# Products of the first feature buffer as three float32r passes, in a decoder block of two attentions and an MLP

## The diff under test

The q1, k1, v1, k2 and v2 products take operands of two float32r parts (high, and the rest low) and sum three products: high by high, low weight by high feature, high weight by low feature. ScalarE writes the high part of the turned buffer, VectorE the low one. Layer-norm 1's gain goes into the weights and its bias into the bias of q, k, v, at the start; weights are first loaded into the place of the probabilities. To make room, the ring of probabilities holds six heads (and PV stands at beats 3 and 5 of a group instead of 4 and 7), the rest of a q or k split has one half instead of two, and the gelu temporaries have two places instead of three.

```diff
-PV_AT, ON_AT, MT_AFTER = {4: (0, 1), 7: (2, 3)}, 10, 2
+PV_AT, ON_AT, MT_AFTER = {3: (0, 1), 5: (2, 3)}, 10, 2
+RING = 3
+def probs_slot(at, head):
+    return (at.n * NH // 2 + head // 2) % RING * 2 + head % 2
...
-        rest = {s: sb(f"rest_{s}", [P, HC, T]) for s in "qk"}
-        gelu_temp = [normed[:].rearrange("p t h -> p (t h)").rearrange("p (c t) -> p c t", t=T), rest["q"][:], rest["k"][:]]
-        gelu_temp.append(gelu_temp[0])
+        rests = sb("rests", [P, HC, T])
+        rest = {"q": rests[:, 0, :], "k": rests[:, 1, :]}
+        gelu_temp = [normed[:].rearrange("p t h -> p (t h)").rearrange("p (c t) -> p c t", t=T), rests[:]] * 2
...
+            if name in low_turned:
+                return low_turned[name], b * HC + part + 1
...
+            for part in range(2 * HC):
+                for c in range(HC):
+                    pe.matmul(pv_out[:, part:part + 1], qkv_raw[:, c, part * P:(part + 1) * P], ln1_b(c),
+                              start=(c == 0), stop=(c == HC - 1))
...
+            def split_by_feature(dst, w_hi, w_lo, at, src_hi, src_lo, low_ready, count):
+                some = slice(at, at + P)
+                for c in range(HC):
+                    pe.matmul(dst, w_hi[:, c, some], src_hi[:, c, :], start=(c == 0), stop=False)
+                for c in range(HC):
+                    pe.matmul(dst, w_lo[:, c, some], src_hi[:, c, :], start=False, stop=False)
+                pe.wait_ge(low_ready, count)
+                for c in range(HC):
+                    last = pe.matmul(dst, w_hi[:, c, some], src_lo[:, c, :], start=False, stop=(c == HC - 1))
+                return last
+            def split_by_token(dst, src_hi, src_lo, w_hi, w_lo, at, t, low_ready, count):
+                some, to = slice(t * P, (t + 1) * P), slice(at, at + H)
+                for c in range(HC):
+                    pe.matmul(dst, src_hi[:, c, some], w_hi[:, c, to], start=(c == 0), stop=False)
+                    pe.matmul(dst, src_hi[:, c, some], w_lo[:, c, to], start=False, stop=False)
+                pe.wait_ge(low_ready, count)
+                for c in range(HC):
+                    last = pe.matmul(dst, src_lo[:, c, some], w_hi[:, c, to], start=False, stop=(c == HC - 1))
+                return last
...
-                        last = by_feature(d, qkv_w, (name == "k1") * H + part * P, feat_a)
+                        last = split_by_feature(d, qkv_hi, qkv_lo, (name == "k1") * H + part * P, feat_a_hi, feat_a_lo,
+                                                low_turned["t1"], (b + 1) * HC)
...
+            act.wait_ge(qkv_loaded, 16)
+            for c in range(HC):
+                nc.scalar.activation(qkv_hi[:, c, :], qkv_raw[:, c, :], ACT.Identity, scale=column("ln1_g", c)
+                                     ).then_inc(qkv_hi_made, 1)
...
+                        elif part % GT == GT // 2:
+                            wait(act, pv_done, at.n * NG + g)
...
+                        nc.scalar.copy(feat_a_hi[:, part, :], d).then_inc(turned[name], 1)
...
-                            wait(act, gelu_ready, b * PAIRS + (pair == 3))
+                            wait(act, gelu_ready, b * PAIRS + max(0, pair - 1))
...
+                    elif name in low_turned:
+                        n = b * HC + part + 1
+                        dve.wait_ge(turned[name], n)
+                        nc.vector.tensor_tensor(feat_a_lo[:, part, :], d, feat_a_hi[:, part, :].bitcast(F32), ALU.subtract
+                                                ).then_inc(low_turned[name], 1)
...
-                        wait(dve, lo[name], b * HC)
+                        wait(dve, lo[name], n - 1)
```

More of the change, by code:

```diff
@@ L29 @@
 BF16 = mybir.dt.bfloat16
+F32R = mybir.dt.float32r
 ACT = mybir.ActivationFunctionType
@@ L275, in block_kernel @@
         dense = stack.enter_context(nc.psum_tensor("dense", [P, 2, T], F32))
-        qkv_w = sb("qkv_w", [P, HC, 3 * H])
+        qkv_hi, qkv_lo = sb("qkv_hi", [P, HC, 3 * H], F32R), sb("qkv_lo", [P, HC, 3 * H], F32R)
         proj1_w = sb("proj1_w", [P, HC, H])
         q2_w = sb("q2_w", [P, HC, H])
-        kv2_w = sb("kv2_w", [P, HC, 2 * H])
+        kv2_hi, kv2_lo = sb("kv2_hi", [P, HC, 2 * H], F32R), sb("kv2_lo", [P, HC, 2 * H], F32R)
         proj2_w = sb("proj2_w", [P, HC, H])
@@ L298, in block_kernel @@
         attn_out = sb("attn_out", [P, TB, H])
-        feat_a = sb("feat_a", [P, HC, T])
+        feat_a_hi, feat_a_lo = sb("feat_a_hi", [P, HC, T], F32R), sb("feat_a_lo", [P, HC, T], F32R)
         feat_b = sb("feat_b", [P, HC, T])
@@ L327, in block_kernel @@
         WMAX = sum(widths("cross"))
-        probs = sb("probs", [P, 2 * GH, WMAX])
+        probs = sb("probs", [P, 2 * RING, WMAX])
+        raw = probs[:].rearrange("p h w -> p (h w)")
+        qkv_raw = raw[:, 0:HC * 3 * H].rearrange("p (c n) -> p c n", c=HC)
+        kv2_raw = raw[:, HC * 3 * H:HC * 5 * H].rearrange("p (c n) -> p c n", c=HC)
         o_turn = sb("o_turn", [P, T])
@@ L346, in block_kernel @@
         late_loaded = sem("late_loaded")
+        bias_folded = sem("bias_folded")
+        bias_added = sem("bias_added")
+        qkv_hi_made = sem("qkv_hi_made")
+        qkv_lo_made = sem("qkv_lo_made")
+        kv2_split = sem("kv2_split")
         const_rows_loaded = [sem(f"const_rows_loaded_{turn_}") for turn_ in range(2)]
@@ L368, in block_kernel @@
         turned = {n: sem(f"{n}_turned") for n in ("t1", "tc", "tx", "t2", "ta1", "ta2")}
+        low_turned = {n: sem(f"{n}_low_turned") for n in ("t1", "tc")}
         hi = {n: sem(f"{n}_hi") for n in stack_loaded}
@@ L442, in _ @@
             sp.dma_start(col[:], cols).then_inc(params_loaded, 16)
-            sp.dma_start(qkv_w[:], w_qkv.rearrange("(c p) n -> p c n", p=P)).then_inc(qkv_loaded, 16)
+            sp.dma_start(qkv_raw, w_qkv.rearrange("(c p) n -> p c n", p=P)).then_inc(qkv_loaded, 16)
             sp.dma_start(row[:], rows.partition_broadcast(P)).then_inc(params_loaded, 16)
@@ L448, in load @@
                 for dst, src in weights:
-                    sp.dma_start(dst[:], src.rearrange("(c p) n -> p c n", p=P)).then_inc(loaded, 16)
-            load(weights_loaded, (proj1_w, w_proj1), (kv2_w, w_kv2), (q2_w, w_q2))
+                    sp.dma_start(dst, src.rearrange("(c p) n -> p c n", p=P)).then_inc(loaded, 16)
+            load(weights_loaded, (proj1_w[:], w_proj1), (kv2_raw, w_kv2), (q2_w[:], w_q2))
             def constant_rows(turn_):
@@ L531, in body @@
                         if at.n == 1 and g == 1:
-                            load(late_loaded, (fc_w, w_fc))
+                            load(late_loaded, (fc_w[:], w_fc))
                         if at.n == 1 and g == 2:
-                            load(late_loaded, (proj2_w, w_proj2), (mlp_w, w_mlp))
+                            load(late_loaded, (proj2_w[:], w_proj2), (mlp_w[:], w_mlp))
                     if name == "m":
@@ L545, in _, with ln1_b @@
             pe.wait_ge(qkv_loaded, 16)
+            pe.wait_ge(params_loaded, 3 * 16)
+            def ln1_b(c):
+                return col[:, COLS["ln1_b"][0] + c:COLS["ln1_b"][0] + c + 1]
+            for part in range(2 * HC):
[3 more added lines that the diff above has]
+            for c in range(HC):
+                last = pe.matmul(pv_out[:, H:2 * H], ln1_b(c).to_broadcast([P, P]), qkv_raw[:, c, 2 * H:3 * H],
+                                 start=(c == 0), stop=(c == HC - 1))
+            last.then_inc(bias_folded, 1)
             def turn(dst, src, part, ready=None, before=0):
@@ L639, in body @@
                                              v_ones[at.n % 2][:, part, head * VW:head * VW + 32],
-                                             probs[:, head % (2 * GH), c0:c0 + w],
+                                             probs[:, probs_slot(at, head), c0:c0 + w],
                                              start=(part == 0), stop=(part == TB - 1))
@@ L672, in body @@
                     elif name in ("q1", "k1"):
+                        if name == "q1" and part == 0 and blike == 0:
+                            pe.wait_ge(qkv_hi_made, 2)
+                            pe.wait_ge(qkv_lo_made, 2)
                         pe.wait_ge(turned["t1"], (b + 1) * HC)
-                        last = by_feature(d, qkv_w, (name == "k1") * H + part * P, feat_a)
+                        last = split_by_feature(d, qkv_hi, qkv_lo, (name == "k1") * H + part * P, feat_a_hi, feat_a_lo,
+                                                low_turned["t1"], (b + 1) * HC)
                     elif name == "q2":
@@ L678, in body @@
                     elif name == "k2":
+                        if part == 0 and blike == 0:
+                            pe.wait_ge(kv2_split, 2)
                         pe.wait_ge(turned["tc"], (b + 1) * HC)
-                        last = by_feature(d, kv2_w, part * P, feat_a)
+                        last = split_by_feature(d, kv2_hi, kv2_lo, part * P, feat_a_hi, feat_a_lo,
```

(78 more changed lines are left out.)

## The computation

```python
x = layer_norm(hidden_states, ln1_g, ln1_b)
q, k, v = jnp.split(x @ c_attn_w + c_attn_b, 3, axis=-1)
a = _attn_core(split_heads(q), split_heads(k), split_heads(v), causal_bool=True)
hidden_states = merge_heads(a) @ attn_proj_w + attn_proj_b + residual
residual = hidden_states
x = layer_norm(hidden_states, lnx_g, lnx_b)
q = x @ q_attn_w + q_attn_b
k, v = jnp.split(encoder_hidden_states @ x_kv_w + x_kv_b, 2, axis=-1)
a = _attn_core(split_heads(q), split_heads(k), split_heads(v), extra_bias=scorer_logits, tril_diag2_additive=True)
hidden_states = residual + merge_heads(a) @ x_proj_w + x_proj_b
residual = hidden_states
x = layer_norm(hidden_states, ln2_g, ln2_b)
h = jax.nn.gelu(x @ fc_w + fc_b, approximate=True)
return residual + (h @ mlp_proj_w + mlp_proj_b)
```

## Baseline

| what | before |
|---|---|
| device time, median of 3 (lowest to highest) | 1183.64 us (1183.34 to 1186.01) |
| span of the profiled execution | 1181.9 us |
| TensorE busy, instructions | 1050.8 us (89%), 7104 |
| VectorE / ScalarE / GpSimd busy | 795.3 (67%) / 605.6 (51%) / 447.1 us (38%) |
| TensorE busy in 430 to 580 us, granted clock | 140.85 of 150 us, 1.00 |
| GpSimd's third part of q or k (L1000), x32 | mean 1183 ns |
| VectorE's rest of q (L875), x32 | mean 751 ns |

### Profiler output for the unedited kernel

How to read it: one execution, slowest core, us unless ns; L and a number is a source line. 1 busy time by engine, 2 the same in 40 slices (tenths; PEclk the granted TensorE clock), 3 DMA queues, 4 the chain that set the end, 5 groups by cost and what they waited for, 6 DMA issues and landing times.

```text
span 1181.9 us, 20170 instructions
## 1 busy us (share of the span) xinstructions
PE 1050.8 (89%) x7104; PEld 631.7 (53%) x7104; DVE 795.3 (67%) x1898; ACT 605.6 (51%) x1154; POOL 447.1 (38%) x818
## 2 busy tenths in 40 slices
PE   5677889898899999998899999999899997898877
PEld 2244545464566545674466645674466644564545
DVE  3557657877866877667867777767876777565223
ACT  1135445556654575446654565545654574456422
POOL 5213434535443523435344533435342424224120
PEclk9778989999999999999999999999999999999989
DMA  6893376372344536262254536263253411400000
GB/s 179 102 147 67 90 124 95 54 99 31 60 63 70 72 56 91 38 92 46 53 71 69 73 50 97 38 87 51 47 77 64 61 54 37 60 15 2 9 9 18
DMA packets 58007, 77.28 MB, mean 65 GB/s; under 512 B 11813, under 2 KB 32373, under 8 KB 57846
## 3 DMA queue, kind: packets, MB, share of 16 engines
q1 hardware_dynamic: 57908, 76.00, 41.0%
HBM read 17.45 MB, written 4.19 MB: 18 GB/s over the span
## 4 chain that ended last, share of the span: by engine, by line
PE 61%; DVE 13%; ACT 10%; issue 5%; DMA 5%; SPq 3%; POOL 2%; DVEq 0%; POOLq 0%; ACTq 0%
PE dense L564 17%; PE dense L558 14%; PE pv_out L638 11%; PE scores L624 8%; DVE row_max L842 5%; PE max_scores L604 5%; PE dense L552 3%; DMA k_stack<-parts_k 3%; PE max_scores L607 3%; SPq L523 2%; ACT probs L731 2%; ACT inner L757 2%; DVE rest_k L875 1%; ACT parts_q L753 1%; DVE max_parts L851 1%
## 5 line engine op out<-in xcount | busy, mean ns | idle before, releaser
L731 ACT ACTIVATE probs<-scores 128x512 f32<-128x512 f32 (+3 forms) x768 | 381.0, 530 | 313.9 <-PE scores L624 310.0
L842 DVE TENSOR_REDUCE row_max<-max_scores 128x1 f32<-128x512 f32 (+6 forms) x1024 | 443.9, 481 | 125.3 <-PE max_scores L607 123.6
L1010 POOL TENSOR_SCALAR_AFFINE_SELECT probs<-probs 128x256 f32<-128x256 f32 x512 | 217.9, 444 | 487.1 <-ACT probs L731 486.0
L624 PE MATMUL scores<-q_stack,k_stack 101*128 101x512 bf16 (+6 forms) x1024 | 269.5, 305 | 32.5 <-ACT probs L731 23.2
L604 PE MATMUL max_scores<-k_stack,q_stack 99*128 99x384 bf16 (+5 forms) x768 | 215.3, 281 | 21.8 <-DVE row_max L842 15.4
L607 PE MATMUL max_scores<-k_stack,q_stack 127*128 127x128 bf16 (+2 forms) x1024 | 185.8, 222 | 0.0
L638 PE MATMUL pv_out<-probs,v_ones 128*32 128x512 f32 (+6 forms) x2048 | 167.2, 444 | 0.0
L564 PE MATMUL dense<-mlp_w,inner 128*128 128x256 f32 x512 | 124.0, 389 | 10.0 <-DVE rest_k L875 4.5
L624 PEld LDWEIGHTS scores<-q_stack,k_stack 101*128 101x128 bf16 x1024 | 89.2, 98 | 79.4 <-ACT probs L731 44.4
L607 PEld LDWEIGHTS max_scores<-k_stack,q_stack 127*128 127x128 bf16 x1024 | 92.4, 100 | 69.5 <-issue 37.1
L604 PEld LDWEIGHTS max_scores<-k_stack,q_stack 99*128 99x128 bf16 x768 | 75.9, 99 | 96.7 <-issue 46.3
(11 more groups left out here) (86 smaller groups left out, 1202.3 us busy)
## 6 DMA issues: line engine op xcount, KB each, us to landing
q_stack<-parts_q SPq DMA_DIRECT2D x192, 128.0 KB
k_stack<-parts_k SPq DMA_DIRECT2D x192, 128.0 KB, 6.3
x_in<-in_x SPq DMA_DIRECT2D x8, 512.0 KB, 8.7
x_in<-in_ctx SPq DMA_DIRECT2D x8, 512.0 KB, 9.2
hidden<-in_x SPq DMA_DIRECT2D x8, 512.0 KB, 6.2
out_y<-hidden SPq DMA_DIRECT2D x32, 128.0 KB, 1.7
k_stack<-inner SPq DMA_DIRECT2D x6, 208.0 KB
q_stack<-max_rows SPq DMA_DIRECT2D x64, 8.0 KB
```

The lines of the kernel that those rows point to most:

```text
L624: last = pe.matmul(scores[:, part % EXP_BANKS, c0:c0 + w], keys[0:KALL, head, kb * P:(kb + 1) * P], queries[0:KALL, head, q0:T], start=Tru ...
L731: nc.scalar.activation(probs[:, head % (2 * GH), c0:c0 + w], scores[:, part % EXP_BANKS, 0:w], ACT.Exp, scale=SCALE).then_inc(exp_done, 1)
L842: last = nc.vector.tensor_reduce(row_max[:, g % 2, c:c + 1], max_scores[:, part % MAX_BANKS, c0:c0 + W[q]], AX.X, ALU.max)
L1010: nc.gpsimd.affine_select(out=v, in_=v, compare_op=ALU.is_ge, fill=0.0, base=q0 - kb * P + LAST[at.kind], pattern=[[0, 2], [1, P]], channe ...
```

## Measured

The kernel now needs 5.4% more time.

The changed kernel takes 1248.51 us (median of 4 runs, 1247.0 to 1250.13) against 1184.2 us before: the ratio is 1.054, 95% interval 1.0526 to 1.0554. It is 64 us slower.

What follows compares the result with a forecast made beforehand. TensorE was taken to bound the kernel, busy about 141 of every 150 us in the steady part. From 1183.6 us, 28 us of gain came off and 14 us (10 waits, 4 start) were added: 1170 us, range 1138 to 1205 us.

Steps and rivals of the forecast that it cites:

- The pace of float32r: q, k and v products on TensorE: streaming like bfloat16 saves 43 us; about 28 us taken as likeliest.
- v held by its weight loads: v products: a 0.19 us load does not hide behind 256 columns, they take 73 us, gain shrinks to 10.5 us.
- a float32r instruction as slow as a float32 one: Changed products on TensorE: would add 72 us, giving about 1255 us; held at one in ten.
- The whole saving: Changed products on TensorE: the likeliest gain of about 28 us is subtracted in full from 1183.6 us.
- The wait for GpSimd: Second half of q and k splits: 32 waits for GpSimd's 1.18 us subtraction put 10 us on the chain.
- The ring should not wait: Ring of six heads: no wait, since earlier probability products free its slots in time; no cost in the sum.
- The start: Start of the kernel: splitting the weights adds 4 us.
- VectorE's 32 subtractions: VectorE: 32 more subtractions of some 0.7 us, about 22 us, mostly inside its idle third.
- The strongest way to slower: v products held by weight loads (gain 10.5 us), GpSimd waits and added subtractions cost 25 us on the chain: about 1198 us.

Runs made afterwards that it cites:

- the products alone: Old kernel with each sum as three float32r products, without VectorE's low-part subtraction, low weight parts and bias fold (high parts stand in): 1177.48 us, ratio 0.9941.

## Looking back

### Why the prediction was wrong

**The main cause.** The changed kernel is 64 us slower, and 45 us of that are the rest buffer with one half: with its second half back, and the rest of the change kept but for low weight parts of the context, it took 1203.5 us for 1248.5 us. The old kernel with this one thing took 1218.0 us for 1185.2 us. VectorE must wait until GpSimd has subtracted on the first half before it writes the second.

**The rest of the 64 us**, step by step between runs: the products alone are worth -7.3 us (1177.5 us); the ring of six heads with its earlier PV adds 17.4 us (1194.9 us); the start, VectorE's subtractions and the two gelu places together add 8.6 us (1203.5 us); the one half adds 45.0 us (1248.5 us). These shares hold for this order of steps: in the changed kernel itself no copy of q or k to bfloat16 took over 0.92 us, where with the ring of six and two halves some took 4.03 us. What the ring costs beside the single half was not measured.

**The pace of float32r: right.** The prediction took a gain between 43 us (bfloat16's pace) and 10.5 us (v held by its weight loads), 28 us as likeliest. One instruction of 512 columns took 0.23 us, one of 256 columns 0.12 us although a load lasts 0.188 us; TensorE saved 20 us at full clock. The prediction also named 1255 us, for a float32r instruction as slow as a float32 one; that the measured 1248.5 us lie close to it is chance, since the pace was not that.

**The whole saving was counted on the path: wrong.** The prediction took all 28 us off the end, because TensorE is busy 94% of the steady part. With the products alone 7.3 us of the 20 us arrived. The v products gave theirs; around q and k the next thing to end is VectorE's row of copies and row maxima, and TensorE's two waits there grew from 0.56 and 1.11 us to 0.98 and 1.44 us. The chain of waits before already led through VectorE there; it was read for the cost of the new wait and not for what a shorter product can bring.

**The wait for GpSimd: the right mechanism, mis-sized.** This is the step that turned the sign. The prediction took 32 waits behind a subtraction of 1.18 us and put 10 us on the chain; 45 us were measured. Only 16 waits showed in the trace, but they lasted 38.8 us, 2.4 us each, because GpSimd walks one list in order: ahead of the subtraction stood a normalisation of 2.26 us, or an addition of 2.38 us. And TensorE lost more than the wait: during 3.14 us of idleness its granted clock fell from 1.00 (2.4 GHz) to 0.50 (1.2 GHz), and eight instructions of 1.99 us took 3.78 us. An estimate from the mean granted clocks (0.947 over 1247.0 us; 0.962 over 1208.2 us with the second half back) gives 132 against 92 us at half clock, so at most 20 of the 45 us, if TensorE was busy all that time. The page "TensorE: Matmul & The Clock Gate" of the Trainium skill says in "What's actually happening" that "the default state is throttled, and activity releases the throttle"; the trace agrees, with 0.50 at the end of the wait and 1.00 again after about 6 us of work without a pause.

**"The ring should not wait": wrong in its price.** The prediction put the ring of six at nothing, since earlier products free its places in time. That TensorE and ScalarE need not wait for the freed places was right, but the ring and PV's earlier place moved the work around them, and together they cost 17.4 us (1194.9 us for 1177.5 us with the products alone). VectorE's copy of q began 0.48 us behind GpSimd's addition instead of 0.90 us, and took 4.03 us in three of the sequences and 2.17 us in another; it took 1.75 us with the products alone and takes 0.43 us undisturbed. The page "SBUF — State Buffer" of the Trainium skill, section "SBUF: two separate sides", describes a lock between GpSimd and a VectorE instruction that is in a two-port mode or has two inputs in SBUF: the one that starts second "fully blocks". The trace agrees as far as such a copy of 4.03 us ended only when GpSimd's run of three kinds of instructions was over (548.4 and 548.2 us); that the copy ran in such a mode, and why another was released after the first of them, no run here shows. Whether the ring or the position of PV does more was not separated.

**The start: mis-sized.** 4 us were predicted for splitting the weights; leaving that work out gave 11.4 us. The cost is less the work than its place: the first statistics stood behind it, at 16.29 us instead of 5.29 us in the old kernel.

**VectorE's 32 subtractions: no cost shown.** Start, subtractions and gelu places together added 8.6 us, no more than the 11.4 us of the start alone. The strongest way to slower in the prediction, v products held by loads and 25 us on the chain, was therefore wrong in its first half and too small in its second.

### What to carry to other kernels

A buffer halved to make room is a wait in disguise: price it by what stands ahead in the releasing engine's list, not by the length of the one instruction that releases it, and add TensorE's half clock, which followed waits of about 3 us here. Before a faster product is counted, look at each place of it for what ends next; here the saving arrived almost only where the v products stand. A change of order that adds no wait of its own can still bring two engines into each other's way.

### What the runs showed of the hardware

- A float32r instruction on 128 x 128 weights passed 512 columns in 0.23 us and 256 columns in 0.12 us, and stands in the trace as one instruction where float32 has two; its weight load lasted 0.188 us, as for float32, and overlapped with the loads around it.
- VectorE's copy of 128 x 512 float32 to bfloat16 in SBUF took 0.43 us alone and up to 4.03 us beside GpSimd, at worst held through one addition and the instructions that followed it without a gap, at other times (1.75 to 2.17 us) until just after the addition.
- In a wait of 3.14 us TensorE's granted clock fell to 0.50, and about 6 us of the work behind it ran at that level. After a wait of 3.49 us at another place it was 1.00 for the first microsecond of work and then 0.50 for about 3.5 us. In the old kernel with one half, five waits of 2.7 to 2.8 us stood before the same MLP product: behind three the clock stayed at 1.00, behind two it fell to 0.50.
